# Summing weight tiles across partitions by a matmul with ones, with a longer convolution thread and a re-drawn interleaving

**Profile.** How to read it: one execution, slowest core, us unless ns; L and a number is a source line. 1 busy time by engine, 2 the same in 40 slices (tenths; PEclk the granted TensorE clock), 3 DMA queues, 4 the chain that set the end, 5 groups by cost and what they waited for, 6 DMA issues and landing times.

```text
span 2721.7 us, 54505 instructions
## 1 busy us (share of the span) xinstructions
PE 2281.9 (84%) x19968; PEld 1746.7 (64%) x19968; DVE 1819.7 (67%) x4599; ACT 1442.9 (53%) x3347; POOL 681.9 (25%) x948
## 2 busy tenths in 40 slices
PE   0414889989889989989998998999898998999887
PEld 0213667766767767666766776676776767676756
DVE  4537586767767676777758676776767677765744
ACT  3523564545646564555556464554656455555634
POOL 0111232222222132223223132222313222322312
PEclk9657889999999989999998999999999999999989
DMA  3310000000000000000000000000000000000000
GB/s 128 109 46 18 10 19 20 19 20 10 10 19 19 20 19 20 19 20 4 16 20 19 20 19 20 10 10 20 19 20 19 20 19 19 3 8 10 1 10 10
DMA packets 83203, 58.31 MB, mean 21 GB/s; under 512 B 67888, under 2 KB 67888, under 8 KB 80944
## 3 DMA queue, kind: packets, MB, share of 16 engines
q1 hardware_dynamic: 82864, 54.02, 7.2%
HBM read 35.14 MB, written 18.87 MB: 20 GB/s over the span
## 4 chain that ended last, share of the span: by engine, by line
PE 54%; issue 19%; DVE 15%; POOL 6%; ACT 4%; DMA 1%; POOLq 0%; DVEq 0%; SPq 0%; ACTq 0%
PE banks L465 37%; PE banks L514 3%; PE banks L560 3%; POOL region_b L862 3%; POOL work_a L800 2%; PE banks L545 2%; PE banks L535 2%; PE banks L508 2%; PE banks L485 1%; PE banks L613 1%; PE banks L476 1%; DVE row_max_b L1239 1%; DVE region_b L1250 1%; PE banks L529 1%; DVE region_b L1207 1%
## 5 line engine op out<-in xcount | busy, mean ns | idle before, releaser
L465 PE MATMUL banks<-region_b,hi_w 128*128 128x288 f16 x2048 | 382.7, 287 | 0.0
L862 POOL TENSOR_TENSOR region_b<-qT_b,region_b 128x288 f16<-128x288 f32 x256 | 226.8, 890 | 536.5 <-ACT region_b L1089 536.5
L465 PE MATMUL banks<-xT_hi_b,hi_w 128*128 128x288 f16 x1024 | 308.7, 301 | 1.4 <-DVE xT_lo_b L1195 1.0
L465 PE MATMUL banks<-xT_lo_b,hi_w 128*128 128x288 f16 x1024 | 307.9, 301 | 0.0
L465 PE MATMUL banks<-xT_hi_b,lo_w 128*128 128x288 f16 x1024 | 307.0, 300 | 0.0
L465 PE MATMUL banks<-region_b,lo_w 128*128 128x288 f16 x1024 | 293.7, 287 | 0.0
L1239 DVE TENSOR_REDUCE row_max_b<-banks 72x16 f32<-72x576 f32 x128 | 95.7, 747 | 244.4 <-PE banks L514 243.2
L465 PEld LDWEIGHTS banks<-region_b,hi_w 128*128 128x128 f16 x2048 | 201.0, 99 | 48.5
L1070 ACT ACTIVATE h_steps<-banks,descale 128x288 int16<-128x288 f32 x256 | 127.5, 498 | 142.4 <-PE banks L465 142.3
L800 POOL TENSOR_TENSOR region_b<-region_b,block 128x288 f32<-128x288 f32 x128 | 85.1, 670 | 397.4 <-ACT region_b L1048 377.4
L800 POOL TENSOR_TENSOR work_a<-kvT_a,block 128x576 f32<-128x576 f32 x128 | 155.4, 1219 | 74.7 <-ACT kvT_a L1021 33.0
(11 more groups left out here) (291 smaller groups left out, 6573.7 us busy)
## 6 DMA issues: line engine op xcount, KB each, us to landing
kvT_a<-conv_out SPq DMA_DIRECT2D x64, 144.0 KB, 3.5
out_tokens<-region_b SPq DMA_DIRECT2D x16, 576.0 KB, 5.0
after_attention_a<-in_x SPq DMA_DIRECT2D x13, 576.0 KB, 3.8
conv_out<-after_attention_a SPq DMA_DIRECT2D x13, 576.0 KB, 3.2
region_b<-in_w SPq DMA_DIRECT2D x6, 1024.0 KB, 4.8
region_b<-in_q SPq DMA_DIRECT2D x2, 1024.0 KB, 6.2
lo_w<-in_o SPq DMA_DIRECT2D x2, 1024.0 KB, 10.3
lo_w<-in_w SPq DMA_DIRECT2D x2, 1024.0 KB, 4.9
```

The source lines that it names most:

```text
L465: r = mm(dst, wp[:, c, cols], xp[:, c, :], start=(c == 0 and k == 0), stop=(c == chunks - 1 and k == 2))
L862: pool.tensor_tensor(al[:, g, :], hs[:, g % FB, :], ah[:, g, :], ALU.subtract).then_inc(al_ok.sem, 1)
```

**Old kernel.**

- median of 3 runs: 2726.73 us (2722.89 to 2731.53)
- the profiled execution's own time: 2723.5 us
- its span: 2721.7 us
- mean granted TensorE clock: 0.92
- busy TensorE matmul / weight load: 2281.9 us (84%) / 1746.7 us (64%)
- busy VectorE / ScalarE / GpSimd: 1819.7 us (67%) / 1442.9 us (53%) / 681.9 us (25%)
- chain that ended last: TensorE 54%, issue 19%, VectorE 15%, GpSimd 6%, ScalarE 4%

**Reference program.**

```python
x = x + conv_layer(group_norm(x), ...)     # twice: 3x3 cells, a small mixing over 32 heads, a gate of 6x6
t = to_tokens(x)                           # (128, 36, 512)
t = t + attention_16_heads(layer_norm(t), Wq, Wk, Wv, Wo)
t = t + ternary_linear(layer_norm(t), weight)   # scale = mean(|weight|)
t = t + grouped_attention(layer_norm(t), Wq, bq, Wk, bk, Wv, bv, Wo, bo)
h = t @ W1.T;  t = t + gelu(round(h / 0.1) * 0.1) @ W2.T
return from_tokens(t)
```

**Modification.** The sum over partitions is made by a matmul of a 128x128 matrix of ones with the column of row sums, one weight step later, and VectorE reads it out of the PSUM bank. For the tile with a bias the bias's square is added by a second matmul into the same bank. The conv thread becomes four steps longer, two in each layer, and within it the mixing matmul comes two steps later. The strings of letters are new in all phases; they are written once for each engine, but all engines have the same string.

```diff
-            pool.partition_all_reduce(wall[:, j:j + 1], wsum[:, j:j + 1], P, RED.add).then_inc(w_all, 1)
...
+                    for u in range(WEIGHT_STEPS):
+                        j = tile_at(u - 1)
+                        if j is not None:
+                            b = take(j, ("wsum", j), w_read, 1)
+                            pe.wait_ge(w_sum, j + 1)
+                            if tiles[j][0] == "v3":
+                                pe.wait_ge(const_ok, 1)
+                                mm(banks[:, b, 0:1], ones_sq, bias_sq, start=True, stop=False)
+                            mm(banks[:, b, 0:1], ones_sq, wsum[:, j:j + 1], start=tiles[j][0] != "v3",
+                               stop=True).then_inc(w_all, 1)
+                        yield
...
-        CONV_STEPS = 37
+        MIX_AFTER = 5
+        CONV_STEPS = 31 + 2 * MIX_AFTER
...
                     for l in range(2):              # TensorE, conv thread
-                        yield from steps(7 + l)
+                        yield from steps(MIX_AFTER + 4 + l)
                         pe.wait_ge(feats_ok.sem, feats_ok.n(i, l + 1))
...
-                        yield from steps(3)         # VectorE, before it waits for the mixing matmul
+                        yield from steps(MIX_AFTER)
...
-                    link(v.tensor_scalar(total, total, 2.0 ** -100, None, ALU.max))
+                    v.tensor_scalar(total, summed, 2.0 ** -100, None, ALU.max).then_inc(w_read.sem, 1)
+                    dve.wait_ge(w_read.sem, w_read.n(j, 1))
...
-        EARLY = list('CCCCCCWCCCCCCWCCCCCCWCCCCCCWCCCCCWCCCCCCCC')
+        EARLY = (    'CCCCCCWCCCCCCCCWCCCCCCWCCCCCCCCWCCCCCWCCCCCCCC')
...
-        WITH_CONV = list(
-            'BBBABBBABBAABABABBABABABABABABBABBABABBABABABABABABABABABABB'
-            'BBACABCACBCACBCAAACCBCCACBABCCBCBCBBABCCCACBCCACBCACBCCABCCB'
-            'CBCBACBCCBCBCABCACB')
+                'BBBABBBABBAABABABBABABABABABABBABBABABBABABABABABABABABABABB'
+                'BBACABCACBCACBCAAACCCCBCCACBABCCBCBCBBABCCCCBCCCABCCCCBACCCA'
+                'CBACBBCBACCBCCBCBCABCAB'
```

More of the change, by code:

```diff
@@ L19 @@
 AX = mybir.AxisListType
-RED = bass.bass_isa.ReduceOp
 P = 128
@@ L260, in build @@
         bias_sq = tokens_ab[:, 80:81]
+        ones_sq = tokens_ab[:, P:2 * P]
         def parts_shape(n):
@@ L298, in build @@
         w_all = sem("w_all")
-        w_bias = sem("w_bias")
+        w_read = sig("w_read")
         w_scale = sem("w_scale")
@@ L381, in build @@
-        BOTH = [x for x in WITH_CONV if x != "C"]
-        STEPS_A = BOTH.count("A")
+        EARLY = (
+            'CCCCCCWCCCCCCCCWCCCCCCWCCCCCCCCWCCCCCWCCCCCCCC')
+        FIRST = {
+            'pe': (
+                'ACAWWCCAWWCCAWCACCCWCAWCCCAWCCAACWCACCWCCCACACWAWCAWWAWCCCWC'
+                'CAWCACWACCACACCACCACDADCDDADDDDDDADDADDADDDDDDADDADDDDDDADAD'
+                'AAAADDADDADDADDDDADAAA'),
+            'act': (
+                'ACAWWCCAWWCCAWCACCCWCAWCCCAWCCAACWCACCWCCCACACWAWCAWWAWCCCWC'
+                'CAWCACWACCACACCACCACDADCDDADDDDDDADDADDADDDDDDADDADDDDDDADAD'
+                'AAAADDADDADDADDDDADAAA'),
+            'dve': (
+                'ACAWWCCAWWCCAWCACCCWCAWCCCAWCCAACWCACCWCCCACACWAWCAWWAWCCCWC'
+                'CAWCACWACCACACCACCACDADCDDADDDDDDADDADDADDDDDDADDADDDDDDADAD'
+                'AAAADDADDADDADDDDADAAA'),
+            'pool': (
+                'ACAWWCCAWWCCAWCACCCWCAWCCCAWCCAACWCACCWCCCACACWAWCAWWAWCCCWC'
+                'CAWCACWACCACACCACCACDADCDDADDDDDDADDADDADDDDDDADDADDDDDDADAD'
+                'AAAADDADDADDADDDDADAAA'),
+            'sp': (
+                'ACAWWCCAWWCCAWCACCCWCAWCCCAWCCAACWCACCWCCCACACWAWCAWWAWCCCWC'
+                'CAWCACWACCACACCACCACDADCDDADDDDDDADDADDADDDDDDADDADDDDDDADAD'
+                'AAAADDADDADDADDDDADAAA'),
+        }
@@ new lines, in build @@
+        LOOP = {
+            'pe': (
+                'BBBABBBABBAABABABBABABABABABABBABBABABBABABABABABABABABABABB'
+                'BBACABCACBCACBCAAACCCCBCCACBABCCBCBCBBABCCCCBCCCABCCCCBACCCA'
+                'CBACBBCBACCBCCBCBCABCAB'),
+            'act': (
+                'BBBABBBABBAABABABBABABABABABABBABBABABBABABABABABABABABABABB'
+                'BBACABCACBCACBCAAACCCCBCCACBABCCBCBCBBABCCCCBCCCABCCCCBACCCA'
+                'CBACBBCBACCBCCBCBCABCAB'),
+            'dve': (
+                'BBBABBBABBAABABABBABABABABABABBABBABABBABABABABABABABABABABB'
+                'BBACABCACBCACBCAAACCCCBCCACBABCCBCBCBBABCCCCBCCCABCCCCBACCCA'
+                'CBACBBCBACCBCCBCBCABCAB'),
+            'pool': (
+                'BBBABBBABBAABABABBABABABABABABBABBABABBABABABABABABABABABABB'
+                'BBACABCACBCACBCAAACCCCBCCACBABCCBCBCBBABCCCCBCCCABCCCCBACCCA'
+                'CBACBBCBACCBCCBCBCABCAB'),
+        }
@@ L384, in run @@
+        BOTH = {e: x.replace('C', '') for e, x in LOOP.items()}
+        STEPS_A = BOTH['pe'].count('A')
         def run(order, **threads):
@@ L403, in hand_over, with turns @@
             yield from rows_in(i + 1 if ahead else None, i)
-        def turns(eng, weights, conv, rows_in, stage_a, stage_b, begin):
+        def turns(name, eng, weights, conv, rows_in, stage_a, stage_b, begin):
             begin("early", 0)
@@ L417, in turns @@
             begin("first", 0)
-            run(FIRST, A=stage_a(0, True), W=w, C=conv(1, early[1]), D=conv(2, early[0]))
+            run(FIRST[name], A=stage_a(0, True), W=w, C=conv(1, early[1]), D=conv(2, early[0]))
             begin("loop", 0)
@@ L421, in turns @@
                 begin("both", i)
-                run(WITH_CONV, A=stage_a(i + 1, True), B=stage_b(i), C=conv((i, 3), steady))
+                run(LOOP[name], A=stage_a(i + 1, True), B=stage_b(i), C=conv((i, 3), steady))
             begin("late", NG - 3)
-            run(BOTH, A=stage_a(NG - 2, True), B=stage_b(NG - 3))
+            run(BOTH[name], A=stage_a(NG - 2, True), B=stage_b(NG - 3))
             begin("tail", NG - 2)
-            run(BOTH, A=stage_a(NG - 1, False), B=stage_b(NG - 2))
+            run(BOTH[name], A=stage_a(NG - 1, False), B=stage_b(NG - 2))
             begin("end", NG - 1)
@@ L650, in weights @@
                 def weights():
-                    yield from steps(WEIGHT_STEPS)
+                    for u in range(WEIGHT_STEPS):
[9 more added lines that the diff above has]
+                        yield
                 def conv(i, place):
@@ L684, in _ @@
                 pe.wait_ge(pad_ok, 1)
-                turns(pe, weights, conv, rows_in, stage_a, stage_b, begin)
+                turns("pe", pe, weights, conv, rows_in, stage_a, stage_b, begin)
             @block.sync
@@ L764, in _ @@
                     next(w if which == "W" else c)
-                run(FIRST, A=stage_a(0, True), W=w, C=conv(1, early[1]), D=conv(2, early[0]))
+                run(FIRST["sp"], A=stage_a(0, True), W=w, C=conv(1, early[1]), D=conv(2, early[0]))
                 with sp.Fori(0, NG - 3) as i:
@@ L897, in conv @@
                                            ALU.mult).then_inc(feats_ok.sem, 1)
-                        yield from steps(11)
+                        yield from steps(MIX_AFTER + 8)
                     yield from steps(2)
@@ L908, in _ @@
                 pool.memset(inv64, 1.0 / 64).then_inc(pool_const, 1)
+                pool.memset(ones_sq, 1.0).then_inc(pool_const, 1)
                 pool.memset(ident[:, :], 0.0).then_inc(pool_const, 1)
@@ L912, in _ @@
                 pool.memset(causal[:, :], 0.0).then_inc(pool_const, 1)
-                pool.wait_ge(pool_const, 6)
+                pool.wait_ge(pool_const, 7)
                 pool.affine_select(out=ident[:, :], in_=ident[:, :], compare_op=ALU.not_equal, fill=1.0,
@@ L918, in _ @@
                                        pattern=[[-d, heads]], channel_multiplier=1).then_inc(pool_const, 1)
-                pool.wait_ge(pool_const, 9)
+                pool.wait_ge(pool_const, 10)
                 for m, d, heads in ((block2, D2, HB2), (block3, D3, G3)):
@@ L923, in _ @@
                 for k0, q0 in enumerate((0, QW)):
-                    pool.wait_ge(pool_const, 11 + k0)
+                    pool.wait_ge(pool_const, 12 + k0)
                     pool.affine_select(out=causal[q0:q0 + QW, :], in_=causal[q0:q0 + QW, :],
@@ L928, in _ @@
                                        pattern=[[1, S]], channel_multiplier=-1).then_inc(pool_const, 1)
-                pool.wait_ge(pool_const, 13)
-                turns(pool, weights, conv, rows_in, stage_a, stage_b, begin)
+                pool.wait_ge(pool_const, 14)
+                turns("pool", pool, weights, conv, rows_in, stage_a, stage_b, begin)
             @block.scalar
@@ L1123, in conv @@
                               accum_out=place.sq[l][:, r:r + 1]).then_inc(csq_ok.sem, 1)
-                        yield from steps(9)
+                        yield from steps(MIX_AFTER + 6)
                         act.wait_ge(up_ok.sem, up_ok.n(i, l + 1))
@@ L1143, in _ @@
                 act.wait_ge(pad_ok, 1)
```

(12 more changed lines are left out.)

**Effect.** About level: a run takes 0.31% more time than it did.

| | before | after |
|---|---|---|
| median of 15 runs | 2723.42 us (2719.79 to 2731.53) | 2732.54 us (2731.38 to 2734.14) |
| ratio to before | | 1.0031, 95% interval 1.0023 to 1.0039 |
| span of the profiled execution | 2721.7 us | 2729.3 us |
| first input load of the loop issued | 369.8 us | 318.8 us |
| 13th and last such load issued | 2239.5 us | 2243.6 us |

A forecast was written before the change was run, and what follows sets the result against it. Dependence chains were taken to bind the preparation, and TensorE's order the loop. From 2727 us, 50 us for the preparation and net 15 us for the loop (19 less 4) came off: 2662 us, range 2605 to 2705 us.

The forecast's parts named there:

- The preparation: Up to 228 us: all 17 partition sums leave GpSimd; 50 of about 70 us of issue time counted as won.
- The first mixing matmul: Loop: TensorE's wait before it shrinks, as it moves behind one more B step of about 1.5 us; 13 iterations give 19 us.
- The second mixing matmul: Loop: it moves ahead of two A steps and one B step and may begin to wait; 4 us taken back.
- The way to the other side: Loop: new strings make TensorE wait some 6 us more per iteration, costing 78 us, about 2755 us; slower had chance 0.05.

**Why the prediction was wrong.**

Forecast were 2662 us (2605 to 2705); measured 2732.5 us, 1.0031 times the time before. The main cause: the new letters of the loop put the ternary layer's steps later and some conv steps ahead of work that other engines wait for, and an iteration took 160.40 instead of 155.81 us. With the loop's order put back, and nothing else, the changed kernel took 2668.8 us, with a period of 155.30 us. Of these 5.1 us per iteration TensorE spends 2.4 us in longer waits and 2.7 us on the same matmuls, for which the lower of its two clock levels was granted longer (20.5 instead of 16.5 us of an iteration). Below, A steps are those of the first attention and the ternary layer, B steps those of the second attention and the feed-forward, and the hand-over is where an iteration leaves its tokens to the next.

**The preparation was to give 50 us: right.** The sums on GpSimd delayed both the weight chain and the work queued behind them on GpSimd, and in the changed kernel the loop's first input load is issued at 318.8 instead of 369.8 us, 51.0 us earlier. The sums alone, moved to TensorE in the kernel before, bring that load to 316.9 us and the whole kernel to 2661.9 us (ratio 0.9755): the sums are the gain, and the new letters of the first phases no part of it. The reading rested on a row of 0.41 us for a sum and the 7.96 us until GpSimd began its next instruction. The Trainium skill, page "Perfetto Trace Analysis", section "GPSIMD Engine Instruction", advises to time such instructions by the spacing of their starts and to distrust the reported span; the trace agrees.

**The first mixing matmul was to stand behind one B step more and give 19 us: wrong, by a miscount.** It stands behind 32 A and 41 B steps in both kernels; the count of 40 for the kernel before, given ahead of the prediction, was one too low. The two conv steps that were put ahead of it are empty. Its wait was 5.8 us before and is 5.8 us after, and the 19 us were nothing.

**The second mixing matmul "may begin to wait; I take back 4 us": the mechanism right, the size too small.** It began to wait 1.04 us in each iteration, some 13.5 us in all. With this matmul moved behind an A step in TensorE's letters alone the time was 2722.1 us, ratio 0.9994 against 1.0031, so the wait cost about 10 us. Without the wait TensorE's idle time fell by only 0.2 us per iteration, and the time of the same matmuls by 1.0 us.

**What was left out made the outcome: the order of A and B steps among themselves, and the conv steps' places on the other engines.** The prediction counted letters ahead of two matmuls of one engine and took the rest of the string as if it had stayed. Three effects lie there, all in the stretch that hands tokens to the next iteration or right behind it:

- The ternary matmuls stand one B step later, the transposes of their result back to rows two. Put back, with the conv steps left at their new places, the period was 157.02 us: 3.4 of the 5.1 us that the order costs, and 2693.2 us in all.
- The last conv step, two rows of 0.76 us on ScalarE, stands ahead of the last A step instead of behind it, and so ahead of four copies that VectorE and then TensorE wait for. With the order of A and B put back VectorE waited 1.52 us for them; with the conv step moved back behind it as well, the period was 155.58 us, 1.4 us less, and 2671.0 us in all. In the changed kernel itself VectorE waits only 0.3 us there, and what this step alone costs beside the new order of A and B was not measured.
- Behind the longer hand-over TensorE was granted 0.69 of its clock over 11 us in 12 of 13 iterations, against 0.84 or 1.00 before. The first matmul behind it starts 2.8 us later in the iteration, 134 matmuls further on it is 4.1 us. The Trainium skill, page "TensorE: Matmul & The Clock Gate", section "Why this matters for your kernels", warns of idle gaps between bursts of matmuls, after which the array goes back to its slower clock; the trace agrees, after a wait of 3.5 to 4.1 us.

Only the conv steps' places put back gave 157.92 us, and the two halves together more than the whole (3.4 + 2.5 against 5.1 us): VectorE's wait of 4.02 us for the second layer's squares, which held the ternary layer's residual back by 0.4 us, and the second mixing matmul's 1.04 us appear only with both halves changed.

**The way to the other side** had been named: some 6 us more per iteration by the new strings, 2755 us, within a chance of 0.05 for slower. It was 4.6 us, in the ternary layer and around the hand-over. What was wrong there was the weight. TensorE was busy 91% of the loop (1696 of 1870 us before), the profile showed it waiting at every hand-over, and 13 iterations multiply each microsecond; a re-drawn order of 60 B and 42 A steps could not be taken as neutral.

**What stays open:** no run changes the clock by itself, so that the longer waits bring the lower level on is read from the rows and not tested; and 0.7 of the 2.7 us of longer matmuls are not explained by it. The loop with its order put back has a period of 155.30 us, and the kernel before 155.81 us, with the same loop instructions in the same order. TensorE is idle for 14.5 us of an iteration in both; the difference lies in its busy time, 140.8 against 141.3 us, with the lower clock level for 16.5 against 17.6 us. Why the level falls less often there, no run tells.

**What to carry to other kernels.**

A change that re-draws the issue order of several engines is two changes: cost the local gain, then follow every dependent chain that crosses an iteration's end through the new order, on all engines and not only the busiest. A step whose result another engine needs soon must not stand behind work that nobody waits for, even 1.4 us of it, since each engine works in its order and the loop multiplies the delay. And where matmuls bind, compare TensorE's busy time for the same matmuls as well as its waits: here more of the loss lay in the busy time (2.7 us) than in the waits (2.4 us). A custom GpSimd instruction is timed by the start of its successor: 17 small sums listed with 0.4 us each held some 50 us of a chain.

**What the runs showed of the hardware.**

The one-column matmul with ones in 32-bit takes two records of 0.57 us together, and VectorE read its result 1.3 us after the end of the sum along the row (16.75 to 18.09 us), where GpSimd's sum had held its queue 7.96 us. In the changed kernel TensorE waits 1.04 us for the second mixing matmul, and its first matmul behind the hand-over starts 0.2 to 0.4 us later than without that wait. The 11 us around the hand-over had a granted clock of 0.69 in 12 of 13 iterations with the wait, and of 0.69 in 8 and 0.84 in 5 without it. The wait's cost of 1.1 us per iteration was 0.2 us of idle time and 1.0 us of the same matmuls taking longer, so the wait of one matmul can be paid for by others.
